# Paired edge operations, 21 gathered rows, 198-column sums in a four-layer graph network

### What does this kernel compute?

```python
def layer0(A, X, W, b):                                  # S = 25
    scores = jnp.where(A != 0, -jnp.arange(N), -inf)
    vals, idx = jax.lax.top_k(scores, S)
    feats = jnp.where((vals > -inf)[..., None], jax.vmap(lambda x, i: x[i])(X, idx), -inf)
    agg = feats.max(axis=2)
    agg = jnp.where(((A != 0).sum(-1) <= S)[..., None], jnp.maximum(agg, 0.0), agg)
    return jax.nn.relu(jnp.einsum('bnf,fo->bno', jnp.concatenate([X, agg], -1), W) + b)

def layer2(node_feats, adj, W, b, a):                    # H = 4 heads of 32 columns
    h = (node_feats @ W.T + b).reshape(B, N, H, C)
    l_src = jnp.einsum('bihc,hc->bih', h, a_src)
    l_dst = jnp.einsum('bjhc,hc->bjh', h, a_dst)
    logits = jax.nn.leaky_relu(l_src[:, :, None, :] + l_dst[:, None, :, :], 0.2)
    probs = jax.nn.softmax(jnp.where(adj[..., None] == 1, logits, NEG_INF), axis=2)
    return jnp.einsum('bijh,bjhc->bihc', probs, h).reshape(B, N, H * C)
```

### What does the change do?

The first four tiles of a graph (after the first graph) gather 21 rows instead of 22, and a fourth one-hot unit replaces the row. VectorE makes the edges of two source tiles with one operation in most places. Layer 2's edge sums keep the three bf16 parts in separate columns: one product of 198 columns instead of three of 66, with ScalarE scaling 99 columns at a time and VectorE adding the three parts and both sides in one reduction. Layer 2's bias is added by product only to its 12 score columns, and to the features by an addition into xc.

```diff
...
 AX = mybir.AxisListType
 
 S = 25
-FIRSTS = (22, 22)
+FIRSTS = (21, 22)
 FIRST_0 = 15
 EPS = 1e-5
 SLOPE = 0.2
...
     CODES = {(1, 5): 4, (2, 10): 6, (3, 6): 8}
     LISTS = {(1, 0): 3, (1, 6): 4, (2, 0): 5, (2, 11): 6, (3, -1): 7, (3, 6): 8}
     MAXIMA = {(1, 2): 0, (2, -1): 1, (2, 3): 2, (2, 7): 3, (2, 14): 4, (3, 1): 5, (3, 7): 6}
-    ONE_HOTS = {(1, 5): (0,), (2, -1): (1, 2), (2, 10): (3,), (2, 12): (4,), (3, -1): (5,)}
-    UNIT_MAXIMA = {(2, -1): 0, (3, 0): 4, (3, 1): 5}
+    ONE_HOTS = {(1, 5): (0,), (2, -1): (1, 2), (2, 10): (4,), (2, 12): (5,), (3, -1): (6,)}
+    UNIT_MAXIMA = {(2, -1): 0, (3, 0): 5, (3, 1): 6}
     HALF_NORMS = ((1, 6), (2, 13))
     EARLY = 2
 
...
         numer = cols[:, 0:2 * (C + 1)].rearrange("p (k c) -> p k c", k=2)
         y = cols[:, 2 * (C + 1):4 * C + 2].rearrange("p (k c) -> p k c", k=2)
         y_exp = cols[:, 4 * C + 2:6 * C + 2].rearrange("p (k c) -> p k c", k=2)
+        wide = cols[:, 2 * (C + 1):2 * (C + 1) + 24 * (C // 2 + 2)].rearrange("p (i s k c) -> p i s k c", i=4, s=2, k=3)
         halves = cols[:, 8 * C:8 * C + 8 * (C + 1)].rearrange("p (k s c) -> p k s c", k=4, s=2)
 
 
...
 
         ps_wa = [ps_s[:, 0, :], ps_acc[:, 0, :], ps_acc[:, 1, :]]
 
-        unit_out = [ps_s[:, 0, :], ps_acc[:, 0, :], ps_acc[:, 1, :], ps_s[:, 0, :], ps_s[:, 1, :], ps_s[:, 0, :]]
+        unit_out = [ps_s[:, 0, :], ps_acc[:, 0, :], ps_acc[:, 1, :], ps_acc[:, 0, :], ps_s[:, 0, :], ps_s[:, 1, :], ps_s[:, 0, :]]
 
         def unit_bank(b, u):
 
...
                 def small(tile):
                     return tile[:, 0:HT].rearrange("p (t h) -> p t h", h=H)
 
-                def split_edges(tiles):
-                    for t in tiles:
-                        dve.wait_ge(rough_ready, b * NR + rough_count(G0[layer], t))
-                        nc.vector.tensor_tensor(edges[:, 0, t, :], edges[:, 0, t, :], mask[:, t, :], ALU.min)\
-                          .then_inc(steep_marked, 1)
-                        dve.wait_ge(steep_marked, b * (2 * T) + (layer == 3) * T + t + 1)
-                        nc.vector.tensor_tensor(edges[:, 2, t, :], mask[:, t, :], edges[:, 0, t, :], ALU.subtract)\
-                          .then_inc(edges_ready, 1)
-
-                def mark_edges(g, tiles):
-                    k = G0[layer] + g
-                    for t in tiles:
-
-                        dve.wait_ge(rough_ready, b * NR + rough_count(k, t if shared(k, t) else ALONE - 1))
-                        if shared(k, t):
-                            ins = nc.vector.tensor_tensor(edges[:, g, t, :], edges[:, g, t, :], mask[:, t, :], ALU.min)
-                        else:
-                            ins = nc.vector.scalar_tensor_tensor(
-                                out=edges[:, g, t, :], in0=s1_row(k).rearrange("p a n -> p (a n)"),
-                                scalar=minus_s2[:, t, g:g + 1], in1=mask[:, t, :],
-                                op0=ALU.is_gt, op1=ALU.mult)
-                        ins.then_inc(edges_ready, 1)
+                def split_edges(tiles, n):
+                    for t in tiles[::n]:
+                        dve.wait_ge(rough_ready, b * NR + rough_count(G0[layer], t + n - 1))
+                        nc.vector.tensor_tensor(edges[:, 0, t:t + n, :], edges[:, 0, t:t + n, :], mask[:, t:t + n, :],
+                                                ALU.min).then_inc(steep_marked, n)
+                        dve.wait_ge(steep_marked, b * (2 * T) + (layer == 3) * T + t + n)
+                        nc.vector.tensor_tensor(edges[:, 2, t:t + n, :], mask[:, t:t + n, :], edges[:, 0, t:t + n, :],
+                                                ALU.subtract).then_inc(edges_ready, n)
+
+                def mark_edges(g, tiles, n):
+                    for t in tiles[::n]:
+                        dve.wait_ge(rough_ready, b * NR + rough_count(G0[layer] + g, t + n - 1))
+                        nc.vector.tensor_tensor(edges[:, g, t:t + n, :], edges[:, g, t:t + n, :], mask[:, t:t + n, :],
+                                                ALU.min).then_inc(edges_ready, n)
 
 
                 dve.wait_ge(wh_sb, b * 24 + 8 * layer)
...
                                                   part[:, 1, c * W:(c + 1) * W], ALU.subtract)
                     if layer != 2:
                         ins.then_inc(nparts_ready, 1)
-                        split_edges(range(c * TC, (c + 1) * TC))
+                        split_edges(range(c * TC, (c + 1) * TC), c + 1)
                         continue
                     step(ins)
                     step.settle()
...
                         npart[:, :, c * W // 2:(c + 1) * W // 2].rearrange("p k (q d) -> p k q d", d=D1),
                         part[:, :, c * W:(c + 1) * W].rearrange("p k (q s d) -> p k q s d", s=2, d=D1)[:, :, :, 1, :],
                         -1.0, None, ALU.mult).then_inc(nparts_ready, 1)
-                    mark_edges(0, range(c * TC, (c + 1) * TC))
+                    mark_edges(0, range(c * TC, (c + 1) * TC), 2)
+                    if more and not c:
+                        fold(b + 1, 1)
+                        pick(b + 1, 3)
                 HG = H // GROUPS[layer]
                 if more and layer == 2:
-                    fold(b + 1, 1)
                     fold(b + 1, 2)
+                    fold(b + 1, 3)
                 for g in range(1, HG):
-                    mark_edges(g, range(T))
+                    mark_edges(g, range(T), 2)
 
                 for i in range(GROUPS[layer] * T):
                     t, g0 = i % T, i // T * HG
                     if (layer, i) in HALF_NORMS:
                         norm(range(T // 2))
                     for g, j in second_group(layer, i - 1):
-                        mark_edges(g, [j])
+                        mark_edges(g, [j], 1)
                     if more:
                         beside(b, layer, i, more2)
                         if (layer, i) == AGG_JOIN:
...
                         continue
 
                     n = b * NA + A0[layer] + i
+                    if layer == 2 and i == 1:
+                        step(nc.vector.tensor_tensor(xc[:, :, :], xc[:, :, :],
+                                                     b2_all[:, 0:C].unsqueeze(1).to_broadcast([P, T, C]), ALU.add))
                     dve.wait_ge(acc_used, n + 1)
 
                     if more and layer == 3:
...
                     step.settle()
                     if layer == 3 and i == T // 2 + 1:
                         dve.wait_ge(x_done, 2 * b + 1)
-                    pair = halves[:, i % 4 - 1:i % 4 + 1, :, 0:HG * D1]
-                    nc.vector.tensor_tensor(numer[:, :, 0:HG * D1], pair[:, :, 0, :], pair[:, :, 1, :], ALU.add)\
-                      .then_inc(pairs_used, 1)
+                    if layer == 2:
+                        pair = wide[:, i % 4 - 1:i % 4 + 1].rearrange("p i s k c -> p i c (s k)")
+                        nc.vector.tensor_reduce(numer[:, :, 0:HG * D1], pair, AX.X, ALU.add).then_inc(pairs_used, 1)
+                    else:
+                        pair = halves[:, i % 4 - 1:i % 4 + 1, :, 0:HG * D1]
+                        nc.vector.tensor_tensor(numer[:, :, 0:HG * D1], pair[:, :, 0, :], pair[:, :, 1, :], ALU.add)\
+                          .then_inc(pairs_used, 1)
                     dve.wait_ge(pairs_used, b * (NA // 2) + (A0[layer] + i + 1) // 2)
                     nv = numer[:, :, 0:HG * D1].rearrange("p k (h d) -> p k h d", d=D1)
 
...
 
                     act.wait_ge(pairs_used, b * (NA // 2) + (A0[layer] + i) // 2 - 1)
                 acc = ps_acc[:, i % 2, 0:2 * HG * D1].rearrange("p (h s d) -> p h s d", h=HG, s=2)
+                acc_w = ps_acc[:, i % 2, 0:HG * 6 * (C // 4 + 1)].rearrange("p (h k s d) -> p h k s d", h=HG, k=3, s=2)
                 for g in range(HG):
                     at = t * H + g0 + g
                     for s, e in enumerate((e1, e2)):
+                        if layer == 2:
+                            ins = nc.scalar.activation(wide[:, i % 4, s, :, g * D1:(g + 1) * D1], acc_w[:, g, :, s, :],
+                                                       ACT.Copy, scale=e[:, at:at + 1])
+                            continue
                         ins = nc.scalar.activation(halves[:, i % 4, s, g * D1:(g + 1) * D1], acc[:, g, s, :],
                                                    ACT.Copy, scale=e[:, at:at + 1])
                 ins.then_inc(acc_used, 1)
...
                     ins = nc.tensor.matmul(ps_w[t % 2][:, 0:WW], hT[:, t * P:(t + 1) * P], wr[layer][:, :],
                                            start=True, stop=(layer != 2))
                     if layer == 2:
-                        ins = nc.tensor.matmul(ps_w[t % 2][:, 0:WW], one[0:1, 0:1].to_broadcast([1, P]), b2_all[0:1, :],
+                        ins = nc.tensor.matmul(ps_w[t % 2][:, C:WW], one[0:1, 0:1].to_broadcast([1, P]), b2_all[0:1, C:WW],
                                                start=False, stop=True)
```

(29 more changed lines are left out.)

### What does the profiler show before the change?

One profiled execution on the slowest core, in us unless ns is written; L12 is line 12 of the kernel. 1 busy time (PEld: TensorE's weight loads), 2 busy tenths in 40 slices (PEclk: granted clock), 3 DMA queues, 4 the chain that ended last, 5 costly groups with the idle time before them and its releaser, 6 DMA issues.

```text
span 2120.1 us, 50183 instructions
## 1 busy us (share of the span) xinstructions
PE 1674.0 (79%) x20517; PEld 1259.4 (59%) x20517; DVE 1585.6 (75%) x3976; ACT 1086.1 (51%) x2161; POOL 1476.2 (70%) x1366
## 2 busy tenths in 40 slices
PE   4879687877879587986888778896878878885786
PEld 2435556666567465675475565674666764764575
DVE  4897767868787768778778687777778787876564
ACT  3232547535655438535565357455484355543473
POOL 4787777777777777777777777777777777871000
PEclk7989889988899788997899888896999887995798
DMA  6346322333223332233223432233322332220000
GB/s 211 114 174 220 90 68 56 76 93 89 60 47 88 89 79 55 60 90 91 67 57 79 91 89 59 55 87 81 79 57 69 99 80 50 46 63 14 1 3 11
DMA packets 93177, 163.54 MB, mean 77 GB/s; under 512 B 25618, under 2 KB 59028, under 8 KB 90900
## 3 DMA queue, kind: packets, MB, share of 16 engines
q0 software_dynamic: 43264, 88.69, 18.3%
q1 hardware_dynamic: 49684, 71.65, 10.3%
HBM read 139.27 MB, written 20.97 MB: 76 GB/s over the span
## 4 chain that ended last, share of the span: by engine, by line
PE 30%; DVE 24%; POOL 21%; issue 12%; ACT 11%; DMA 1%; DVEq 0%; ACTq 0%; SPq 0%; POOLq 0%
POOL gathered L478 21%; PE ps_acc L1468 8%; ACT edges L1096 5%; PE ps_x L1410 3%; PE ps_acc L1396 3%; PE ps_s L1279 3%; PE ps_acc L1476 3%; DVE edges L710 3%; DVE edges L713 3%; DVE part L779 2%; PE ps_s L1306 2%; ACT cols L1161 2%; PE ps_acc L1481 1%; PE ps_acc L1399 1%; PE ps_x L1319 1%
## 5 line engine op out<-in xcount | busy, mean ns | idle before, releaser
L478 POOL DMA_INDIRECT gathered<-h_table,index x1352 | 1473.7, 1090 | 437.3 <-issue 410.8
L1468 PE MATMUL ps_acc<-part,edges 128*128 128x129 bf16 x6144 | 399.9, 226 | 105.9 <-DVE edges L713 105.2
L1468 PEld LDWEIGHTS ps_acc<-part,edges 128*128 128x128 bf16 x6144 | 377.9, 101 | 123.4 <-issue 93.0
L1476 PE MATMUL ps_acc<-part,edges 128*128 128x66 bf16 x6144 | 306.0, 198 | 55.2 <-DVE edges L722 43.8
L1161 ACT ACTIVATE cols<-ps_acc,t_neg 128x33 f32<-128x33 f32 (+1 forms) x384 | 130.9, 353 | 365.0 <-PE ps_acc L1468 257.1
L1476 PEld LDWEIGHTS ps_acc<-part,edges 128*128 128x128 bf16 x6144 | 273.7, 101 | 65.4 <-DVE aggT L645 29.8
L1096 ACT ACTIVATE edges<-ps_x,s_steep 128x1024 bf16<-128x1024 f32 x256 | 267.5, 1131 | 25.3 <-PE ps_x L1410 24.5
L1481 PE MATMUL ps_acc<-npart,mask 128*128 128x66 bf16 x3072 | 273.0, 200 | 0.0
L722 DVE TENSOR_TENSOR edges<-edges,mask 128x1024 bf16<-128x1024 bf16 x256 | 166.6, 691 | 34.6 <-ACT edges L1096 31.0
L1306 PE MATMUL ps_s<-edges,h_part 128*128 128x512 bf16 x672 | 165.8, 408 | 6.8 <-DVE aggT L642 6.8
L1481 PEld LDWEIGHTS ps_acc<-npart,mask 128*128 128x128 bf16 x3072 | 169.7, 101 | 0.0
(11 more groups left out here) (160 smaller groups left out, 2809.7 us busy)
## 6 DMA issues: line engine op xcount, KB each, us to landing
adj_in<-in_adj_dram SPq DMA_DIRECT2D x64, 512.0 KB
gathered<-h_table,index POOLq DMA_INDIRECT x1352
h_table<-edges SPq DMA_DIRECT2D x16, 1024.0 KB, 6.4
edges<-in_x_dram SPq DMA_DIRECT2D x8, 512.0 KB, 5.1
x_next<-h_table SPq DMA_DIRECT2D x32, 128.0 KB
h<-h_table SPq DMA_DIRECT2D x32, 128.0 KB
x_next<-in_x_dram SPq DMA_DIRECT2D x8, 512.0 KB
out_dram<-xc SPq DMA_DIRECT2D x16, 256.0 KB, 3.3
```

What stands on the lines that cost most here:

```text
L478: nc.gpsimd.indirect_dma_start(out=gathered[:, t % SLOTS, k * C:(k + 1) * C], out_offset=None, in_=rows, in_offset=bass.IndirectOffsetOnAx ...
L1468: ins = nc.tensor.matmul(acc[:, side * D1:(side + 1) * D1], edges[:, 2 * side, j, t * P:(t + 1) * P], part[:, k, at:at + D1], start=(j == ...
L1476: nc.tensor.matmul(acc[:, g * 2 * D1:(g + 1) * 2 * D1], edges[:, g0 + g, j, t * P:(t + 1) * P], part[:, k, at:at + 2 * D1], start=(j == g ...
```

### How long did it take before?

| what | before |
|---|---|
| time, median of 3 | 2129.74 us (2128.22 to 2131.5) |
| the profiled execution: time, span | 2121.84 us, 2120.1 us |
| mean granted TensorE clock | 0.856 |
| TensorE busy | 1674.0 us (79%) |
| VectorE busy | 1585.6 us (75%) |
| ScalarE busy | 1086.1 us (51%) |
| GpSimd busy | 1476.2 us (70%), 1352 gathers |

### What was expected?

It took the chain of engines other than GpSimd, about 245 us a batch, as the bound. +2.4 us a batch, +17 us over seven, less 4 us of gathers and some 6 us, made +7 us: 2136.5 us, range 2098 to 2158 us.

### What happened to the run time?

The edit cost 1.9% of the run time.

| what | before | after |
|---|---|---|
| time, median | 2129.28 us | 2169.91 us (2165.47 to 2173.81) |
| ratio to before | | 1.0189, interval 1.0164 to 1.0213 |
| the profiled execution: time, span | 2121.84 us, 2120.1 us | 2173.81 us, 2172.1 us |
| mean granted TensorE clock of that execution | 0.856 | 0.845 |
| TensorE busy | 1674.0 us | 1690.9 us |

The change made the kernel 1.9% slower, 41 us. VectorE is busy 81 us more. The first view is the costliest VectorE groups of the kernel after, forms kept apart, in the columns of the earlier trace rows. They answer to those rows: the addition over 128x132 of before has become a reduction over 128x792.

The account below looks back on a forecast made before the run.

Parts of the forecast that it names:

- The direction it thought likelier: Whole kernel: slower by over 0.2%, chance 0.49, against 0.36 for faster by over 0.2% and 0.15 for within 0.2%.
- the gathers look like the bound: GpSimd never pauses, but VectorE waits for gathered rows only once, 4.4 us in the whole run.
- The 4 us counted as a gain: GpSimd's gathers: the 28 that go away can return about 4 us in the whole run.
- the reduction costs 1.0 us more at four of eight places: Layer 2's sums on VectorE: four of eight reductions stand where VectorE carries the chain, adding 4 us a batch.
- the row of 1474 ns: VectorE: nearest reduction in the earlier profile, over 768 elements, 1474 ns against 294 ns of today's addition.
- the sum: Gives and takes in the other engines' chain: +2.4 us a batch, over seven batches +17 us.
- the paired edges and the smaller bias product give 4 us a graph: Per batch: paired edge operations give about 1 us; layer 2's bias product, cut to 12 columns, 3 us less.
- The addition that replaces it: VectorE's bias addition: claimed to mostly hide, with no term in the sum.
- the wider products save only 0.7 us a graph: Layer 2's sums on TensorE: 9 x 66 or 3 x 198 columns, the same total, so only 0.7 us gained.
- the wider scalings cost 1.6 us: ScalarE, 99 columns instead of 33: 28 scalings add 1.6 us a batch while ScalarE carries the chain.
- the fourth unit costs 1.5 us a graph: Fourth one-hot product partly fills a 4.2 us wait, but its marks and maximum delay VectorE: 1.5 us a batch.
- some 6 us of the delays would not last through the chain: Whole run: some 6 us taken off the total, since not every delay will last through the chain.

### Why was the prediction wrong?

The prediction was 2136.5 us, in a range from 2098 to 2158 us; measured were 2169.9 us against 2129.3 us. The direction it thought likelier was right, the size was not.

The main cause of the slowdown is the reduction on VectorE. The change replaces 64 additions of 294 ns, which join two sums of layer 2, by 64 reductions over 792 strided elements of 1594 ns; about half of them stand where VectorE carries the chain. With an addition in the reduction's place (only the first of the three parts added) and all the rest of the change kept, the kernel took 2128.1 us in the median of ten runs, 42 us less, as much as the whole loss; of these runs, those at a granted clock like that of the changed kernel took 22 us less. Layer 2's sums became 37 us shorter over seven graphs. With a reduction of 836 ns merely added at these places to the kernel before, it took 2156.6 us, 28.7 us more. That the time at these places costs is shown; how much depends on the clock that a run gets, from 22 us to 49 us (by the six faster of the ten runs).

Point by point:

- That the gathers look like the bound and are not, since VectorE waits for them only once: right for this change. After the change VectorE never waits for gathered rows and GpSimd waits 53.9 us for VectorE. The 4 us counted as a gain were not seen on their own. It does not hold beside other neighbours: with just the paired edges and the bias changed, and 22 rows gathered, VectorE waited five times for gathered rows, 18.9 us in all, while GpSimd waited only 0.6 us for VectorE to free a buffer.
- That the reduction costs 1.0 us more at four of eight places, 4 us a graph: the mechanism was right, the size too small. It costs 1.3 us more, where the row of 1474 ns that the sum went by would have given 1.2 us. Layer 2's stretch of sums lost 5.3 us a graph to it on average (37.0 us over seven, where the sum had 28 us). That is about four times 1.3 us, so the count of four places held.
- That the paired edges and the smaller bias product give 4 us a graph: this is the step that failed most. With only these two left of the change the kernel took 2140.9 us, 13 us slower than before, where the sum had 28 us faster; these 41 us are more than the 33 us by which the whole sum missed. Part of this is the wait for gathered rows of the first point. Were all 18.9 us of it taken out, 2119.7 of the 2138.6 us of the profiled execution would be left, against 2120.1 us before; this estimate leaves a gain of about nothing, and not of 28 us. The bias product shrank from 140 to 12 columns, but only from 0.76 to 0.53 us at the low clock (1.2 GHz) and from 0.43 to 0.32 us at the high one (2.4 GHz), so 1.4 us a graph and not 3. The addition that replaces it takes VectorE 1.22 us a graph, which the sum put at nothing; whether it hides was not tried. A pair also lets TensorE start later than one tile: in layer 3 of the fourth graph it waits 1.58 and 0.83 us for two pairs of edges where it waited 0.44, 0.39, 0.47 and 0.46 us for four single tiles, 0.65 us more.
- That the wider products save only 0.7 us a graph and the wider scalings cost 1.6 us, together 6 us over seven graphs: not shown. The kernel with narrow products and scalings put back took 2151.4 us, and the one with wide ones and a plain addition 2128.1 us, 23 us in favour of the wide ones by the medians. Their profiled executions, at clocks 0.852 and 0.850, differ by only 2 us, and layer 2's sums are 2.3 us longer with the wide ones over seven graphs. So most of the 23 us is in the runs that were granted a higher clock. Why those occur was not settled.
- That the fourth unit costs 1.5 us a graph: over seven graphs the sum had 10.5 us, and beside the narrow products it cost 10.5 us by the medians (2140.9 to 2151.4 us). That the two agree is luck. Layer 2's scores, in which it lies, became 19.7 us longer, 2.8 us a graph, and other stretches gave part of it back, as the wait for gathered rows went from 18.9 us to nothing. Beside the wide products the sign turned: with the rows put back there, the kernel took 2190.0 us, 20 us more.
- That some 6 us of the delays would not last through the chain: the sum gave no reason for it, and no run shows it by itself. With the plain addition in the reduction's place layer 2's sums gave 37.0 us and the profiled execution only 27.0 us, but with the reduction added to the kernel before they lost 23.9 us and the profiled execution 34.0 us.

The parts do not add up in any fixed way, because the time of a stretch depends on the clock TensorE gets in it. With the reduction's operands laid side by side it took 975 ns instead of 1594 ns and layer 2's sums became 15 us shorter over seven graphs, yet the kernel took 2170.7 us: layer 1's sums, unchanged work, became 9.4 us longer and its scores 3.5 us. This is the second thing that the sum lacked: it had no term for a change in one stretch that moves the clock of another. The same stretch of 516 products took 56.0 us at a granted clock of 0.90 and 61.6 us at 0.78 in one execution. And the clock fell behind a long wait of TensorE: after a wait of 4.2 us the first products of layer 2's sums took 6.3 us at a granted clock of 0.73, and after a wait of 1.6 us they took 4.4 us at 1.00.

The Trainium skill, "TensorE: Matmul & The Clock Gate", section "HAM oscillation — how this bites in real kernels", describes a kernel whose TensorE falls back to the lower clock again and again because it waits in each round. The two waits just named agree in kind. The traces do not tell which wait decides in the other stretches.

### What carries over to other kernels?

Count a change by the engine that carries the chain at that place: an operation that merges three sums moved work from TensorE, which was busy 1.8 us less there in the graph measured, to VectorE, which was busy 9.6 us more, and VectorE held the end. A wait of 4.4 us in 2120 us says what fewer gathers return beside the other engines as they are, and no more: where the row was kept and other parts changed, the wait grew to 18.9 us. So look at the waits again after each part. Where the granted clock moves, try each part of a bundle by itself and in place, since here the fourth one-hot unit cost 10 us or saved 20 us depending on its neighbours.

### What did the runs show of the hardware?

- A float32 reduction on VectorE over 792 elements takes 975 ns with the six addends side by side and 1594 ns with a stride of 264 bytes between them. The Trainium skill, "SBUF — State Buffer", section "Door 1: The DMA port swizzle", says that an access which moves on to a new line of 16 bytes pays a penalty. By that rule the strided form must be the slower one, and the two runs agree, by 619 ns.
- ScalarE's scaling of 99 columns starts every 0.23 us, of 33 columns every 0.17 us. Three times the columns cost a third more.
- Cutting a float32 product with one row of weights from 140 to 12 columns took it only from 0.76 to 0.53 us at the low clock, for the two matmuls that the trace shows for each.
- Runs of the same kernel can settle into different patterns of clock: one kernel had 2112, 2128 and 2148 us in its ten runs at mean clocks of 0.875, 0.865 and 0.849, with nothing between.
- The same 1352 gathers kept GpSimd busy for 1473.7, 1491.7 and 1510.5 us in three kernels that differ only in what the other engines do. No run shows what makes them longer.
